# Second mixture centred by an accumulated sum with its second unit wide first; fourth mixture with two units on centred tokens

### Which function is being tuned?

```python
def _layernorm(x, eps=1e-05):
    m = jnp.mean(x, -1, keepdims=True); v = jnp.var(x, -1, keepdims=True)
    return (x - m) / jnp.sqrt(v + eps)

# second mixture (n = 3 in the kernel, L = 1), x2 = layernorm(h)
scores = sigmoid(x2 @ gate_weight.T)           # then groups, top 2 of 8, w / sum(w)
h1 = einsum('td,eid->tei', x2, w1); h3 = einsum('td,eid->tei', x2, w3)
y = einsum('tei,edi,te->td', silu(h1) * h3, w2, cw)
z = silu(x2 @ sw1.T) * (x2 @ sw3.T) @ sw2.T    # shared expert
h = h + y + z

# fourth mixture (n = 7, L = 3), x = layernorm(h)
logits = relu(x @ Wr1.T + br1) @ Wr2.T + br2   # top 2 of 8, softmax
h = h + sum_e cw[e] * (relu(x @ W1[e].T + b1[e]) @ W2[e].T + b2[e])
```

### Which lines change?

In the second mixture (n = 3) the trilinear layer's last addition accumulates its sum into hsum, and centring takes its mean from it on VectorE, both parts, before the batch statistics; the narrow tokens are copied right behind the statistics; ScalarE's centring of the narrow part and the two fillers between the statistics and the transposes fall away; the spreading of the reciprocal root moves from behind four matmul groups to behind seven; the second unit does its wide matmuls first. In the fourth mixture (n = 7) the second unit is projected from centred tokens too, and its hidden values are scaled by VectorE into a second half of hid0.

```diff
--- before.py
+++ after.py
@@ -124,7 +124,8 @@
 PT_BANKS, SUM_BANKS = (4, 6), (3, 7)
 V_BANKS, KT_BANKS, QT_BANKS = (3, 2), (6, 7), (4, 1)
 X_BANKS = (4, 6)
-RSTD_BANK, RSTD_AT, GATE_AT = 3, (4, 4, 4, 8), 5
+RSTD_BANK, RSTD_AT, GATE_AT = 3, (4, 7, 4, 8), 5
+SUMMED = (3, 7)
 XT_BANKS = ((0, 1), (4, 3))
 
 STREAM_BANK = (Y_BANK, ATT_BANK, None, None, None, ATT_BANK, None, None)
@@ -171,7 +172,7 @@
         rstd_row = sb("rstd_row", [128, T])
         rstd = sb("rstd", [128, 1])
         lg = sb("lg", [128, GMAX])
-        hid0 = sb("hid0", [128, HB])
+        hid0 = sb("hid0", [128, 2 * HB])
         st = sb("st", [128, 9])
         mv = sb("mv", [128, 2])
         nt = sb("nt", [128, 14])
@@ -317,14 +318,18 @@
             c0, c1 = (0, 2 * w) if half is None else (half * w, (half + 1) * w)
             return ps[:, U % H_BANKS, c0:c1]
 
-        def first_hidden(L, half):
+        def first_hidden(L, half, u=0):
 
             w = UNITS_OF[MOE[L]["u0"]]["h"] * T
-            return hid0[:, half * w:(half + 1) * w]
+            return hid0[:, u * HB + half * w:u * HB + (half + 1) * w]
+
+        def centred_units(L):
+
+            return 2 if L == 3 else 1
 
         def hidden_of(L, u, half):
 
-            return hidden_psum(MOE[L]["u0"] + u, half) if u else first_hidden(L, half)
+            return hidden_psum(MOE[L]["u0"] + u, half) if u >= centred_units(L) else first_hidden(L, half, u)
 
         def y_of(L, e):
 
@@ -422,7 +427,7 @@
             def transpose_x(n, twice=False):
 
                 keep_busy(BUSY_SUMS[n], G_BANK)
-                if n < 7:
+                if n not in SUMMED:
                     pe.wait_ge(mean_ready, n + 1)
                     keep_busy(BUSY_NORM[n], G_BANK)
                 for part in range(2):
@@ -662,12 +667,12 @@
 
                         pe.wait_ge(act_ready, U - H_BANKS + 1)
                     pe.wait_ge(w_loaded[U], 16)
-                    if u == 1:
-                        pe.wait_ge(xn_ready, 2 * L + 2 - (L == 3))
-                    wide_x, low_x = (xm, xlow) if u else (xc, xclow)
+                    if L < 3 and u == 1:
+                        pe.wait_ge(xn_ready, 2 * L + 2 - (L == 1))
+                    wide_x, low_x = (xm, xlow) if u >= centred_units(L) else (xc, xclow)
                     pairs = hid.rearrange("p (a b t) -> p a b t", a=2, b=x["h"])
                     wide, narrow = list(range(len(wu))), list(range(len(wu), n_up))
-                    order = narrow + wide if u > (L == 3) else wide + narrow
+                    order = narrow + wide if u > L % 2 else wide + narrow
                     for at, i in enumerate(order):
                         j = i - len(wu)
                         if j < 0:
@@ -679,9 +684,10 @@
                             pe.wait_ge(diag_ready, L + 1)
                             pe.matmul(ps[:, RSTD_BANK, 0:T], ones[:, :], rstd_diag[:, :], start=True,
                                       stop=True).then_inc(rstd_psum, 1)
-                        if L == 3 and u == 1 and j == 0:
+                        if L % 2 and u == 1 and j == 0:
                             pe.wait_ge(xn_ready, 2 * L + 2)
-                            router_hidden()
+                            if L == 3:
+                                router_hidden()
                         if u == 0 and at == GATE_AT:
                             pe.wait_ge(x1_ready, X1_TAKEN.index(n) + 1)
                             if L < 3:
@@ -735,7 +741,7 @@
 
             def centre(n):
 
-                if n == 7:
+                if n in SUMMED:
                     return
                 sc_.wait_ge(mean_ready, n + 1)
                 if n % 2:
@@ -846,10 +852,10 @@
 
                 def hidden_there(u, half):
 
-                    if u:
+                    if u >= centred_units(L):
                         sc_.wait_ge(h_psum, u0 + u + 1)
                     else:
-                        sc_.wait_ge(h_scaled, 2 * L + half + 1)
+                        sc_.wait_ge(h_scaled, 2 * (L + u) + half + 1)
 
                 def add_bias(u):
 
@@ -1123,7 +1129,7 @@
                 dve.wait_ge(trio_psum, 1)
                 dve.wait_ge(h_saved, n + 1)
                 stt(out=h[0:T, :], in0=ps[0:T, 4, 0:D], scalar=psumr[0:T, :], in1=h[0:T, :],
-                         op0=ALU.mult, op1=ALU.add).then_inc(h_saved, 1)
+                         op0=ALU.mult, op1=ALU.add, accum_out=hsum[0:T, :]).then_inc(h_saved, 1)
                 dve.wait_ge(h_saved, n + 2)
 
             def convolution(n):
@@ -1223,7 +1229,8 @@
 
                 if L >= 2:
                     if L == 3:
-                        scale_hidden()
+                        scale_hidden(0)
+                        scale_hidden(1)
                     dve.wait_ge(gate_psum, L + 1)
                     if L == 2:
                         dve.wait_ge(rstd_taken, L + 1)
@@ -1284,17 +1291,18 @@
                 m = MOE[L]
                 u0 = m["u0"]
                 layernorm(n)
-                if n < 7:
+                if n not in SUMMED:
                     take_x1(n)
                 if n == 5:
                     add_normalised(n)
                 scale_tokens(n)
 
-                def scale_hidden():
-
-                    dve.wait_ge(h_psum, u0 + 1)
+                def scale_hidden(u=0):
+
+                    dve.wait_ge(h_psum, u0 + u + 1)
                     for half in range(2):
-                        src, to = (x.rearrange("p (b t) -> p b t", t=T) for x in (hidden_psum(u0, half), first_hidden(L, half)))
+                        src, to = (x.rearrange("p (b t) -> p b t", t=T)
+                                   for x in (hidden_psum(u0 + u, half), first_hidden(L, half, u)))
                         tt(to, src, rstd_row[:, :].unsqueeze(1).broadcast_to([128, UNITS_OF[u0]["h"], T]),
                            ALU.mult).then_inc(h_scaled, 1)
```

### What does the profiler show before the change?

How to read it: one execution, slowest core, us unless ns; L and a number is a source line. 1 busy time by engine, 2 the same in 40 slices (tenths; PEclk the granted TensorE clock), 3 DMA queues, 4 the chain that set the end, 5 groups by cost and what they waited for, 6 DMA issues and landing times.

```text
span 168.2 us, 3628 instructions; the slowest of 8 cores (167.2 to 168.2 us)
## 1 busy us (share of the span) xinstructions
PE 162.5 (97%) x1328; PEld 146.5 (87%) x1328; DVE 93.4 (56%) x369; ACT 70.6 (42%) x275; POOL 2.9 (2%) x14
## 2 busy tenths in 40 slices
PE   7999999999899999999999999999999999999993
PEld 5778799997689888799999999999788889999982
DVE  3056776569477966787565655557767723100010
ACT  3025049363243424037645547689111054434330
POOL 5000000000000000000000000000000000000000
PEclk9999999999999999999999999999999999999999
DMA  4999999999999999940699998998700000000000
GB/s 149 215 299 342 324 332 342 329 318 327 358 347 330 324 357 324 337 158 0 205 254 282 302 348 296 326 296 313 254 37 2 0 4 0 0 4 0 2 0 12
DMA packets 6285, 35.54 MB, mean 211 GB/s; under 512 B 694, under 2 KB 1276, under 8 KB 5244
## 3 DMA queue, kind: packets, MB, share of 16 engines
q1 hardware_dynamic: 6264, 35.32, 64.4%
q10 hardware_dynamic: 4, 0.00, 0.0%
HBM read 35.26 MB, written 0.05 MB: 210 GB/s over the span
## 4 chain that ended last, share of the span: by engine, by line
PE 88%; DVE 6%; issue 2%; ACT 2%; POOL 0%; DVEq 0%; ACTq 0%; POOLq 0%
PE ps L690 23%; PE ps L642 22%; PE ps L694 14%; PE ps L404 8%; PE ps L399 3%; PE ps L603 2%; PE ps L476 2%; PE ps L499 2%; PE ps L519 2%; PE ps L418 2%; PE ps L450 1%; DVE h L1359 1%; PE ps L569 1%; PE ps L535 1%; DVE st L1002 1%
## 5 line engine op out<-in xcount | busy, mean ns | idle before, releaser
L642 PE MATMUL ps<-ring,actT 128*68 128x192 f32 x244 | 53.6, 327 | 0.0
L690 PEld LDWEIGHTS ps<-xm,ring 128*128 128x128 f32 x344 | 50.4, 191 | 2.3 <-issue 0.6
L690 PE MATMUL ps<-xm,ring 128*128 128x68 f32 x344 | 49.7, 260 | 0.4 <-DVE xm L1057 0.4
L642 PEld LDWEIGHTS ps<-ring,actT 128*68 128x68 f32 x244 | 27.9, 141 | 2.3 <-DVE actT L1336 0.2
L404 PE MATMUL ps<-filler 128*128 128x256 bf16 x175 | 25.2, 284 | 1.6 <-POOL filler L941 1.1
L694 PE MATMUL ps<-xlow,ring 128*128 128x136 f32 x172 | 25.8, 286 | 0.0
L404 PEld LDWEIGHTS ps<-filler 128*128 128x128 bf16 x175 | 17.2, 103 | 5.9 <-DVE mv L1003 1.7
L694 PEld LDWEIGHTS ps<-xlow,ring 128*128 128x128 f32 x172 | 22.2, 190 | 0.1
L865 ACT ACTIVATE gate<-ps,bias_of 128x68 f32<-128x68 f32 x59 | 14.4, 314 | 16.7 <-PE ps L690 16.7
L1359 DVE SCALAR_TENSOR_TENSOR h<-ps,cw,h 68x192 f32<-68x192 f32 x21 | 8.6, 409 | 22.3 <-PE ps L642 22.3
L892 ACT ACTIVATE actT<-ps,bias_of 128x68 f32<-128x68 f32 x42 | 9.5, 324 | 14.0 <-PE ps L690 14.0
(11 more groups left out here) (230 smaller groups left out, 186.5 us busy)
## 6 DMA issues: line engine op xcount, KB each, us to landing
ring<-W_dram SPq DMA_DIRECT2D x24, 864.0 KB, 24.7
ring<-W_dram SPq DMA_DIRECT2D x8, 1152.0 KB, 9.5
p_l<-p_l_dram SPq DMA_DIRECT2D x1, 955.0 KB, 10.5
p_l<-p_l_dram SPq DMA_DIRECT2D x1, 905.0 KB, 27.1
p_l<-p_l_dram SPq DMA_DIRECT2D x1, 595.0 KB, 7.1
ring<-W_dram SPq DMA_DIRECT2D x1, 576.0 KB, 19.7
shared<-patches_dram SPq DMA_DIRECT2D x1, 390.0 KB, 3.8
p_m<-p_m_dram SPq DMA_DIRECT2D x1, 368.0 KB, 7.8
```

What stands on the lines that cost most here:

```text
L642: last = pe.matmul(y_of(L, e), actT[:, U % ACT_BUFS, k * T:(k + 1) * T], wd[k], start=(b == 0), stop=(b == m["down"] - 1))
L690: last = pe.matmul(hid[:, i * T:(i + 1) * T], wu[i], wide_x[:, :], start=(at == 0), stop=(at == n_up - 1))
```

### How long did it take before?

| | |
|---|---|
| time, median of 3 (us) | 170.42 (170.28 to 170.56) |
| profiled execution: its own time / span of the slowest core (us) | 170.05 / 168.2 |
| TensorE matmul busy | 162.5 us, 97% |
| VectorE busy | 93.4 us, 56% |
| ScalarE busy | 70.6 us, 42% |
| granted TensorE clock | 1.0 on all cores |
| chain that ended last | PE 88%, DVE 6%, issue 2%, ACT 2% |
| idle of L690 matmuls with xm, before it | 0.4 us, ended by DVE xm L1057 |
| the fourth mixture's router relu on ScalarE (rT, L832), start | 137.69 |
| scaling of the first unit's hidden values (L1298), both halves | 0.65 us |

### Did it help?

About level: a run takes 0.23% less time than it did.

The changed kernel takes 170.05 us (median of 14 runs, 169.59 to 170.55) against 170.37 us (170.06 to 170.57) before: ratio 0.9977, 95% interval [0.9967, 0.9987], so it is faster by 0.13% to 0.33%. The profiled execution took 170.08 us and its slowest core spans 168.2 us, as before. The spans of the cores differ among themselves by about 1 us, because VectorE starts its first batch statistics, which wait for the patches, between 7.2 and 8.6 us in these two traces; 0.3 us can't be read from one span.

What follows compares the result with a forecast made beforehand. TensorE, 97% busy, was taken to bound the kernel. The second mixture's likeliest +0.05 us and the fourth's -0.1 summed to about nothing: 170.4 us, range 169.95 to 170.75; faster 0.22, same 0.69, slower 0.09.

Steps and rivals of the forecast that it cites:

- the first unit of the second mixture: Second mixture: the accumulated sum spares two statistics operations ahead of centring, so this unit starts some 0.6 us earlier.
- The scaled tokens: Second mixture: statistics and narrow copies precede the reciprocal root, so these tokens start at 49.52 instead of 49.19.
- The second unit: Second mixture: beginning wide, it starts at 49.85 against 50.06, leaving 0.2 us of the 0.6.
- first step: Second mixture: first activation ends at 54.15, was 53.93; down projections begin near 54.2, was 54.13; net likeliest +0.05 us.
- the pause: VectorE's idle time before the second mixture's first activation; the forecast moved it along, starting that activation at about 53.8.
- the delay of the gating chain: Second mixture: VectorE's gating follows the token-scaling multiply, 0.33 us late, with about 0.1 taken back before the hidden scaling.
- The 0.1: Second mixture: a pause in front of VectorE's hidden scaling takes back about 0.1 us of the 0.33 delay.
- second step: Fourth mixture: logits need the router's relu on ScalarE, busy with six activations until 137.59; TensorE would gain 0.1 us.
- The wait that the change removed: Fourth mixture: the centred second unit removes TensorE's 0.4 us wait for the scaled tokens.
- The second scaling on VectorE: Fourth mixture: this operation (0.65 us) fits just ahead of the logits.
- The strongest other way: Both mixtures: gating hides behind the projections and both early starts survive, 0.2 + 0.4, giving 169.8 us; faster overall had 0.22.

### Why was the prediction half right: the first hand-over in each mixture was seen, what came through to the next was not?

The time measured was 170.05 us, 0.9977 of before [0.9967, 0.9987]. The prediction named 170.4 us with a range of 169.95 to 170.75, which holds it, but it summed the change to about nothing (+0.05 - 0.1 us) and called no change likeliest (0.69). The kernel is faster, by a little but clear of the noise; that the range holds the time is owed to its width and not to the sum. The cause: TensorE reaches its next obligatory work earlier in both mixtures, 0.19 us in the second (the down projections start 8.37 us after the last sum into h instead of 8.56) and 0.21 us in the fourth (the logits start at 6.88 instead of 7.08, and the last sum ends at 34.44 instead of 34.65). With only one mixture's part put in, the chain from the first statistics to the last sum was 0.21 us (fourth) and 0.18 us (second) shorter; with both it is 0.40 us shorter, of 157.74.

Right: the first unit of the second mixture starts 0.60 us earlier (1.39 us after the sum, 1.99 before), as said, and most of that is given back, since the reciprocal root now stands behind the statistics and the narrow copies. The scaled tokens come at 3.96 us, 0.33 later than before; 0.33 later was predicted. The second unit, which now begins with the wide matmuls, starts at 4.30 instead of 4.49; 0.2 earlier was predicted. With that unit put back to narrow first it started at 4.51 and the down projections at 8.57: the early centring gains nothing unless the unit behind it takes the operand that is ready first.

Wrong, first step: that the first activation, behind VectorE's gating, would come about 0.2 us too late and hold the down projections at about their old start (net +0.05 us in this mixture, where -0.19 was measured). Two terms of it failed.

The first is the pause. The prediction moved the 0.35 us that VectorE idled between the gating weights and that activation along with the rest, as if it belonged to the chain. It belongs to the place in the instruction stream. After the change the weights end 0.07 us later and the activation starts 0.24 us earlier. Three unrelated VectorE memsets put into the kernel before, in idle time, took the pause away (activation at 7.68 instead of 7.99) without moving the down projections (8.57), so before the change it was hidden behind TensorE. With three VectorE memsets ahead of it taken out of the changed kernel (two made later, one by GpSimd), the pause was back, the activation stood at 8.05 instead of 7.75, and the down projections started at 8.48 instead of 8.37. So of the 0.19 us gained in the second mixture, about 0.1 is owed to the pause that went away by chance, and the change as such is worth about 0.09 there.

The second is the delay of the gating chain. Even with the pause the forecast for this mixture was too dark by 0.14 us (+0.05 against -0.09): the gating weights came 0.07 us later, where 0.23 was assumed (0.33 less 0.1). The 0.1, that the first unit's hidden values would be there when the hidden scaling asks for them, came as predicted (0.20 instead of 0.30 us from the start of the operation ahead). What the prediction had not seen is another 0.15: ScalarE's exponential of the gate scores now runs before the multiply that scales the tokens instead of behind it, so that from that multiply to the first gating operation it is 0.37 us instead of 0.52.

Wrong, second step: the fourth mixture's gain was put at 0.1 us, the gap between the end of the first unit's six activations on ScalarE (137.59) and the start of the router's relu (137.69). That TensorE would be held by this relu was right, but the gap doesn't measure how much earlier it can start. In the kernel before, the relu was held by its operand: it waits for the last of the router's matmuls, whose row ends at 137.32 + 0.33 = 137.65. In the changed kernel that operand is there 0.62 us earlier (5.86 us after the sum instead of 6.48) and ScalarE holds the relu. It then starts at 137.85, while the six activations run from 136.37 to 137.94: 1.48 us after their start instead of 1.66, and 0.09 ahead of the end that their row shows. So the relu came 0.19 us sooner against the sum (6.32 instead of 6.51), and the logits 0.2 us sooner. The second scaling on VectorE was done before VectorE read the logits, as said.

The wait that the change removed was sized too small as well. The idle column gives TensorE 0.39 us ahead of the fourth mixture's second unit, which the prediction took as 0.4, but with the wait gone that unit begins 0.63 us earlier (3.61 instead of 4.24). This did no harm to the forecast, as the relu lets only 0.21 through.

The strongest other way, with 0.2 and 0.4 us surviving and 169.8 us, is not what happened either: the fourth mixture's earlier start was cut to 0.21 us by ScalarE, and half of the second mixture's hangs on the vanished pause.

The timed ratios of the single parts, 0.9973 [0.9955, 0.9992] for the fourth mixture's and 0.9978 [0.9966, 0.9990] for the second's, can't share out 0.4 us; the split rests on distances in the traces, which repeat within 0.03 us on all eight cores.

### What carries over to other kernels?

An operand that is ready earlier is worth only what the next hand-over leaves of it: here 0.60 us at the first unit became 0.19 at the second, and only because that unit was also turned to begin with the operand that comes first. Before moving an idle gap along with a chain, ask what ends it; a gap that nothing in the program explains may belong to the place in the stream, and any edit ahead of it can take it away or put it on the critical path. A gap between two instructions of an engine says how long the second can be moved up only if that engine was what held it: here the relu was held by TensorE (0.04 us behind its matmuls) and not by the activations ahead of it. Where effects are a tenth of a per cent, measure distances from start to start between two named instructions on every core, rather than times or the idle column (0.39 us idle there, 0.63 us gained).

### What did the runs show of the hardware?

- VectorE shows pauses of 0.31 to 0.35 us that hang on where an instruction stands in its stream and not on its work. One stood ahead of the second mixture's first activation on all eight cores before, vanished with three instructions more ahead of it, and came back in the changed kernel with three fewer. Another of 0.35 us appeared in the convolution (idle 0.66 instead of 0.31) when two instructions were added 250 places earlier, and made the chain 0.2 us longer. Counting all of VectorE's records in the traces, waits for semaphores included (a match-replace and a sum with accumulated output are two each), the pause lies right ahead of place 188 in the three kernels that have it at the activation (a wait, 0.46 us behind the record before it, where the same two stand 0.10 apart in the changed kernel) and right ahead of place 444 in the one that has it in the convolution (0.42 us instead of 0.07): 256 places apart, on all eight cores. The Trainium skill, page "Runtime: NRT & Kernel Launch", section "Instruction fetch mechanics", says that the instruction memory is refilled in blocks of 256 instructions and that the cost of crossing a block's edge is mostly hidden. The distance agrees. That the refill is the cause is argued, not shown: in the changed kernel place 188 is the reciprocal ahead of the gating weights, which starts 0.19 us behind the operation before it, as it does in the kernel before, and no pause shows. What the runs show, whatever makes the pause, is that it can lie on the critical path.
- ScalarE's row of an instruction can start before the row ahead of it ends: the router's relu starts at 137.85 where the six activations end at 137.94.
- The idle time that the rows give TensorE can be less than what removing the wait gains: 0.39 us idle ahead of the fourth mixture's second unit by the matmuls' row (0.56 by the weight loads'), and a start 0.63 us earlier without it.
- The accumulated output of the sum into h is read by a row of its own of 0.08 us, and the centring that takes it starts 0.46 us after the sum's start (45.83 to 46.29).
